# One VectorE reduction for the absolute maximum over four feed-forward blocks

## The edit

The four ScalarE Abs and three VectorE maxima of a batch are replaced by one VectorE `tensor_reduce` that reads `u` with the block index innermost (a step of 256 floats), takes absolute values as it reads, and writes `hm`. `fa` is then free once a block's `u` is written, and ScalarE's wait before the next batch's base changes accordingly. The hand-written orders of all four compute engines are shifted along: which call stands where, with the same calls otherwise.

```diff
             def ffn_bias(d, c):
-                    act.wait_ge(hm_ready.sem, hm_ready.at(d - 1, max(c, 1)))
+                    act.wait_ge(u_ready[c].sem, u_ready[c].at(d - 1))
...
-            def hidden_abs(d, c):
-                act.wait_ge(u_ready[c].sem, u_ready[c].at(d))
-                act.activation(flat(fa[:, c, :, :]), u[d % 2][:, c, :], ACT.Abs).then_inc(abs_ready[c].sem, 1)
...
-            def hidden_max(d, c):
-                for new in (0, 1) if c == 1 else (c,):
-                    dve.wait_ge(abs_ready[new].sem, abs_ready[new].at(d))
-                if c > 1:
-                    dve.wait_ge(hm_ready.sem, hm_ready.at(d, c - 1))
-                elif d:
+            def hidden_max(d):
+                for c in range(FB):
+                    dve.wait_ge(u_ready[c].sem, u_ready[c].at(d))
+                if d:
                     bank_of["MAX", d - 1].wait(dve, ("MAX", d - 1))
-                dve.tensor_tensor(hm[:, :], flat(fa[:, 0, :, :]) if c == 1 else hm[:, :], flat(fa[:, c, :, :]), ALU.max)\
+                dve.tensor_reduce(hm[:, :], u[d % 2][:, :, :].rearrange("p c w -> p w c"), AX.X, ALU.max, apply_absolute_value=True)\
                    .then_inc(hm_ready.sem, 1)
...
             # ScalarE's order, last batch
+            ffn_swish(3, 1)
             ffn_swish(3, 2)
-            ffn_swish(3, 1)
-            hidden_abs(3, 1)
             ffn_swish(3, 0)
-            hidden_abs(3, 0)
-            hidden_abs(3, 2)
             ffn_swish(3, 3)
-            hidden_abs(3, 3)
```

More of the change, by code:

```diff
@@ L345, in build @@
         C3a, C3b = (Chain(f"C3_{t}", last, range(t, t + 1), sem, C_STEPS) for t in range(NT))
-        f_base, f_tap, f_tanh, u_ready, abs_ready = (
-            [sig(f"{n}{c}") for c in range(FB)] for n in ("f_base", "f_tap", "f_tanh", "u_ready", "abs_ready"))
+        f_base, f_tap, f_tanh, u_ready = (
+            [sig(f"{n}{c}") for c in range(FB)] for n in ("f_base", "f_tap", "f_tanh", "u_ready"))
         f_taps = sig("f_taps")
-        hm_ready, scaled, qi_ready = sig("hm_ready", FB - 1), sig("scaled", FB - 1), [sig(f"qi_ready{c}") for c in range(FB)]
+        hm_ready, scaled, qi_ready = sig("hm_ready"), sig("scaled", FB - 1), [sig(f"qi_ready{c}") for c in range(FB)]
         ud_ready, us_ready, um_ready, st3_ready, mv3_ready, rs3_ready, shift_ready = (
@@ L518, in ffn_silu @@
                 pool.tensor_tensor(h, h, flat(fa[:, c, :, :]), ALU.mult).then_inc(u_ready[c].sem, 1)
+            clear_weights()
             setup()
             rms_rsqrt(0)
-            clear_values(0)
             split_xn(0)
             projections_low()
-            clear_weights()
             rms_rsqrt(1)
+            clear_values(0)
+            clear_values(1)
             rms_rsqrt(2)
@@ L533, in _ @@
             memory_mask()
-            clear_values(1)
+            split_xn(2)
             gate_y(0)
@@ L539, in _ @@
             x1_shifted(C0)
+            round_weights(0)
             split_xn(3)
-            split_xn(2)
-            round_weights(0)
             norm_rsqrt(C0, 2)
@@ L555, in _ @@
             value_silu(3, 1)
+            x1_shifted(C1)
             norm_rsqrt(C1, 2)
@@ L816, in _ @@
             conv_bias(0, 0)
+            conv_bias(0, 1)
             rms_squares(3)
-            conv_bias(0, 1)
             head_high(0)
             norm_weight(1)
+            head_high(1)
             norm_weight(3)
+            copy_p(0, 0)
             copy_p(0, 1)
             norm_weight(2)
-            head_high(1)
             head_high(2)
-            copy_p(0, 0)
             head_high(3)
@@ L834, in _ @@
             copy_p(0, 6)
+            copy_p(0, 5)
             copy_p(0, 4)
@@ L839, in _ @@
             place_cum()
+            scaled_output()
             copy_keys(0)
@@ L842, in _ @@
             decay_exp(0, 0)
-            scaled_output()
             decay_exp(0, 1)
             decay_exp(0, 2)
+            decay_exp(0, 3)
             memory_decays()
-            decay_exp(0, 3)
             conv_bias(1, 0)
+            copy_keys(1)
             conv_bias(1, 1)
-            copy_p(1, 1)
             copy_p(1, 0)
             copy_out(C0)
-            copy_keys(1)
+            copy_p(1, 1)
             copy_memory_values(C0)
@@ L856, in _ @@
             value_tanh(1, 1)
+            copy_p(1, 3)
             copy_p(1, 2)
             copy_p(1, 7)
-            copy_p(1, 3)
             copy_p(1, 4)
@@ L870, in _ @@
             second_sum(C0)
+            place_v(1)
             decay_exp(1, 3)
-            place_v(1)
-            copy_p(2, 3)
             conv_bias(2, 0)
             conv_bias(2, 1)
-            copy_p(2, 0)
[L877 to L881, removed]
+            copy_p(2, 3)
+            copy_p(2, 1)
+            copy_p(2, 5)
+            copy_out(C1)
+            copy_p(2, 2)
+            copy_memory_values(C1)
+            copy_p(2, 0)
+            value_tanh(2, 0)
+            conv_bias(3, 0)
+            copy_p(2, 6)
             copy_xq_hi(0)
-            value_tanh(2, 0)
+            copy_p(2, 4)
             value_tanh(2, 1)
-            copy_p(2, 4)
             copy_p(2, 7)
-            copy_p(2, 6)
             ffn_bias(0, 0)
+            decay_exp(2, 0)
             decay_exp(2, 1)
-            conv_bias(3, 0)
             gate_tanh(2)
-            decay_exp(2, 0)
             ffn_tanh(0, 0)
@@ L899, in _ @@
             conv_bias(3, 1)
+            copy_p(3, 1)
             ffn_tanh(0, 1)
-            copy_p(3, 1)
-            hidden_abs(0, 0)
+            attention_exp(C1)
+            ffn_bias(0, 2)
             value_tanh(3, 0)
-            attention_exp(C1)
             ffn_bias(0, 3)
             copy_weights(C1)
-            ffn_bias(0, 2)
-            value_tanh(3, 1)
             copy_p(3, 0)
+            ffn_tanh(0, 3)
             second_sum(C1)
             ffn_tanh(0, 2)
-            ffn_tanh(0, 3)
-            hidden_abs(0, 1)
+            value_tanh(3, 1)
+            copy_p(3, 3)
+            copy_p(3, 5)
+            copy_p(3, 7)
             copy_p(3, 2)
[L915 to L918, removed]
             copy_out(C2)
             gate_tanh(3)
-            copy_p(3, 7)
             copy_p(3, 4)
             copy_p(3, 6)
+            copy_memory_values(C2)
             decay_exp(3, 0)
-            copy_memory_values(C2)
-            decay_exp(3, 1)
             place_v(3)
             decay_exp(3, 2)
+            decay_exp(3, 1)
             decay_exp(3, 3)
@@ L931, in _ @@
             copy_x1T(C2)
+            ffn_bias(1, 0)
+            ffn_bias(1, 2)
             ffn_bias(1, 1)
-            ffn_bias(1, 0)
             attention_exp(C2)
+            copy_out(C3b)
             copy_out(C3a)
-            ffn_bias(1, 2)
-            copy_out(C3b)
+            ffn_tanh(1, 2)
+            ffn_tanh(1, 1)
             copy_weights(C2)
-            ffn_tanh(1, 1)
+            copy_memory_values(C3a)
+            ffn_bias(1, 3)
             ffn_tanh(1, 0)
-            copy_memory_values(C3a)
-            ffn_tanh(1, 2)
             copy_memory_values(C3b)
             second_sum(C2)
-            ffn_bias(1, 3)
-            hidden_abs(1, 1)
-            hidden_abs(1, 0)
+            ffn_tanh(1, 3)
             copy_x1T(C3a)
-            ffn_tanh(1, 3)
-            hidden_abs(1, 2)
-            hidden_abs(1, 3)
             copy_x1T(C3b)
+            attention_exp(C3b)
             attention_exp(C3a)
-            attention_exp(C3b)
             copy_weights(C3a)
@@ L959, in _ @@
             second_sum(C3b)
+            ffn_bias(2, 1)
+            ffn_bias(2, 0)
+            ffn_bias(2, 2)
             ffn_bias(2, 3)
-            ffn_bias(2, 1)
-            ffn_bias(2, 2)
-            ffn_bias(2, 0)
+            ffn_swish(2, 1)
             ffn_swish(2, 0)
+            copy_xq_hi(3)
             ffn_swish(2, 2)
[L966 to L970, removed]
             ffn_swish(2, 3)
-            hidden_abs(2, 3)
+            ffn_bias(3, 2)
             ffn_bias(3, 1)
-            ffn_bias(3, 2)
             ffn_bias(3, 0)
             ffn_bias(3, 3)
+            ffn_swish(3, 1)
             ffn_swish(3, 2)
-            ffn_swish(3, 1)
-            hidden_abs(3, 1)
             ffn_swish(3, 0)
-            hidden_abs(3, 0)
-            hidden_abs(3, 2)
             ffn_swish(3, 3)
-            hidden_abs(3, 3)
+            last_apply(0)
             last_apply(1)
-            last_apply(0)
             last_apply(2)
@@ L1324, in _ @@
             rms_apply(0)
+            conv_tap(0, 0, 1)
+            rms_apply(1)
             rms_apply(2)
-            rms_apply(1)
-            conv_tap(0, 0, 1)
-            conv_tap(0, 0, 2)
             rms_apply(3)
             head_low(0)
+            conv_tap(0, 0, 2)
+            head_low(1)
             conv_tap(0, 1, 1)
@@ L1352, in _ @@
             conv_tap(1, 0, 3)
+            conv_tap(1, 1, 1)
+            conv_tap(1, 1, 2)
+            context_values(1)
+            conv_tap(1, 1, 3)
```

(310 more changed lines are left out.)

4 lines of the change are left out of this document (removed).

## The program it belongs to

```python
def act_quant(x):
    scale = 127.0 / jnp.clip(jnp.max(jnp.abs(x), axis=-1, keepdims=True), 1e-05)
    return jnp.clip(jnp.round(x * scale), -128, 127) / scale

h = bit_linear(x, w1)                       # 128 -> 512 channels
h = depthwise_conv1d(h.transpose(0, 2, 1), conv_w, conv_b).transpose(0, 2, 1)
h = jax.nn.silu(h)
return bit_linear(h, w2)                    # act_quant(h): one maximum of |h| per token over 512 channels
```

## Where the time went without the edit

| | before |
|---|---|
| median of 3 runs | 154.87 us (153.04 to 156.4) |
| profiled execution | 152.32 us, span 150.5 us on its slowest core |
| TensorE busy | 127.8 us (85%) |
| VectorE busy | 99.8 us (66%) |
| ScalarE busy | 97.8 us (65%) |
| GpSimd busy | 60.8 us (40%) |
| chain that ended last | PE 58%, DVE 15%, ACT 9%, DMA 9% |

### Its profile

The page is one execution under the profiler, slowest core; times in us unless marked ns, Lnnn a source line. Parts: engine busy times, 40 slices in busy tenths (PEclk is TensorE's granted clock), DMA queues, the critical chain, the costliest instruction groups (busy, mean ns, idle before and its releaser), DMA issues.

```text
span 150.5 us, 3639 instructions; the slowest of 8 cores (148.0 to 150.5 us)
## 1 busy us (share of the span) xinstructions
PE 127.8 (85%) x1294; PEld 94.0 (62%) x1294; DVE 99.8 (66%) x338; ACT 97.8 (65%) x254; POOL 60.8 (40%) x107
## 2 busy tenths in 40 slices
PE   0497899879999999999999999999887896598720
PEld 0236899736789955898856998638663672273310
DVE  0205370630769406997457999997799999969980
ACT  5256759949744786544996999245974529868413
POOL 0494000492332694250564094123565548004231
PEclk9999999999999999999999999999999559869996
DMA  6598991000000000000000000000000000000011
GB/s 105 217 251 229 360 320 67 0 0 4 0 4 2 0 0 4 2 4 0 4 0 0 4 2 0 7 0 4 0 0 0 4 0 2 0 0 2 1 69 70
DMA packets 2277, 6.55 MB, mean 44 GB/s; under 512 B 258, under 2 KB 1026, under 8 KB 2132
## 3 DMA queue, kind: packets, MB, share of 16 engines
q1 hardware_dynamic: 2260, 6.33, 13.9%
HBM read 5.81 MB, written 0.52 MB: 42 GB/s over the span
## 4 chain that ended last, share of the span: by engine, by line
PE 58%; DVE 15%; ACT 9%; DMA 9%; issue 3%; SPq 2%; POOL 1%; POOLq 0%; ACTq 0%; DVEq 0%
DMA P<-in_wb 9%; PE pIdle L1600 2%; PE pP L1758 2%; PE pM L1758 2%; DVE fa L1228 2%; ACT P L665 2%; PE pC L1758 2%; SPq L393 2%; DVE u L1276 2%; PE pP L1623 1%; PE pP L1784 1%; PE pP L1743 1%; PE pDEC L1758 1%; PE pA L1771 1%; PE pDEC L1623 1%
## 5 line engine op out<-in xcount | busy, mean ns | idle before, releaser
L1600 PE MATMUL pIdle<-warm_src 128*128 128x512 bf16 x64 | 19.9, 454 | 0.0
L1600 PEld LDWEIGHTS pIdle<-warm_src 128*128 128x128 bf16 x64 | 7.2, 115 | 7.3 <-issue 3.5
L435 POOL TENSOR_TENSOR rs_c<-rs_c,half_pow 128x2 f32<-128x2 f32 (+1 forms) x15 | 10.5, 702 | 1.2
L483 POOL TENSOR_TENSOR Yg<-yd,gT 128x512 f32<-128x512 f32 x4 | 5.1, 1286 | 13.0 <-DVE yd L1100 13.0
L434 POOL TENSOR_SCALAR rs_c<-mv_c 128x2 f32<-128x2 f32 (+1 forms) x15 | 3.2, 216 | 16.1 <-DVE mv_c L1131 15.6
L998 DVE TENSOR_SCALAR xs<-x_s,rstd_a 128x128 f32<-128x128 f32 x8 | 2.4, 429 | 10.5 <-POOL rstd_a L435 10.5
L511 POOL TENSOR_TENSOR fa<-h_taps,fa 128x252 f32<-128x252 f32 x8 | 5.4, 677 | 8.5 <-ACT h_taps L772 8.1
L806 ACT ACTIVATE x_s<-xs,shift_d,rs_d 128x128 f32<-128x128 f32 x8 | 3.4, 484 | 6.0 <-DVE shift_d L1321 6.0
L464 POOL TENSOR_SCALAR later_s<-later_s,w_scale 128x512 f32<-128x512 f32 x2 | 1.5, 738 | 14.2 <-DVE w_scale L1045 14.2
L665 ACT ACTIVATE P<-pP 128x512 f32<-128x512 f32 x9 | 5.4, 602 | 2.6 <-PE pP L1625 2.6
L475 POOL TENSOR_SCALAR vT<-vT 128x256 f32<-128x256 f32 x8 | 3.4, 426 | 8.7 <-ACT vT L693 8.7
(11 more groups left out here) (527 smaller groups left out, 492.2 us busy)
## 6 DMA issues: line engine op xcount, KB each, us to landing
later_s<-in_later SPq DMA_DIRECT2D x1, 1417.5 KB, 17.2
P<-in_wc SPq DMA_DIRECT2D x2, 512.0 KB, 9.5
P<-in_wb SPq DMA_DIRECT2D x2, 512.0 KB, 11.4
bf_s<-in_bf SPq DMA_DIRECT2D x1, 544.0 KB, 14.5
ctxT<-in_ctx_t SPq DMA_DIRECT2D x1, 512.0 KB, 17.9
out_x<-x_s SPq DMA_DIRECT2D x4, 128.0 KB, 1.9
x_s<-in_x SPq DMA_DIRECT2D x1, 384.0 KB, 6.5
wvg<-in_w_vg SPq DMA_DIRECT2D x1, 256.0 KB, 5.8
```

Of the source, the lines that this page charges most:

```text
L435: return pool.tensor_tensor(dst, dst, half_pow[:, 0:dst.shape[-1]], ALU.pow)
L483: pool.tensor_tensor(Yg[n % 2][:, :, :], yd[:, :, :], gT[n % 2][:, :, :], ALU.mult).then_inc(Yg_ready.sem, 1)
L1600: pe.matmul(idle_bank[:, :], warm_src[:, 0:1].broadcast_to([128, 128]), warm_src[:, 0:1].broadcast_to([128, 512]), start=True, stop=True)
```

## A guess before measuring

Prediction: TensorE sets the pace from 75 to 95 us, VectorE from 120 to 130 us; small gains and losses, with unpriced orders, were taken as 0.5 us off: 154.87 - 0.5, about 154.4 us, range 152.2 to 157.4 us.

## Measured

Run time went up by 1.4%.

The changed kernel is slower: 155.74 us median against 153.19 us, both of 20 runs; the ratio is 1.0136 (95% interval 1.0106 to 1.0166), so about 2.1 us were lost, which is within 2% but clear of the noise. Some executions fall into a slower state, and the ratio compares those of the faster state alone, so it is not the quotient of the two medians. Its profiled execution took 154.50 us, with a span of 152.5 us on the slowest core.

What follows compares the result with a forecast made beforehand.

Steps and rivals of the forecast that it cites:

- The direction: Whole kernel: 0.5 us off 154.87 us, about 154.4 us; within 2% at 0.70, slower by over 2% at 0.17.
- The price of the reduction: VectorE, once a batch: about 1.2 us over 1024 elements, from 0.417 us for 256 plus about 1 ns per further element.
- VectorE's sum: VectorE, each batch: maxima of 1.26 us removed, a reduction of about 1.2 us added, so hardly any change.
- The way to slower that was named: VectorE's reduction reads values 256 elements apart; at twice the time it costs 2.3 us, kernel about 157.8 us; chance a quarter.
- Batch 0's maximum: From 75 to 95 us TensorE is busy for all 20 us, so ScalarE or VectorE time saved only fills waits.
- ScalarE's 6.4 us: Sixteen Abs removed from ScalarE, 6.4 us in all, said to lie mostly off the path.
- The last batch: At the very end: up to 0.4 us won before the last Silu, about 0.25 us lost after it to the whole reduction.
- The other orders: Other shifted orders of calls: not priced from the rows, taken into the 0.5 us off the kernel.

## Review

### Why the prediction was wrong

**The direction.** The forecast was 0.5 us below the time before; the kernel became 1.36% slower. The main cause is the step of 256 values (1 KB) between the four values that the reduction compares. With it one reduction takes 1.94 us; with the same 1024 values read in memory order (a maximum over other values, for the timing alone) and nothing else changed, it takes 1.22 us and the kernel goes from a ratio of 1.0136 to 0.9904 against the kernel before. The shifted orders are not the cause: with the orders of before, the reduction with the step gave 1.0233 (1.013 to 1.0336). With three maxima in place of the reduction, which leave the absolute value out, the changed kernel took 0.9951 of the time before. That 155.74 us still lies inside the range of 152.2 to 157.4 us is in part luck: the forecast counted from 154.87 us, the median of three runs, and 20 runs of the same kernel gave 153.19 us.

**The price of the reduction** is the step that failed. It was extrapolated to 1.2 us from a reduction over 256 values that lie side by side. For neighbours that was right (1.22 us measured). The changed kernel reads other addresses, for which no row of before stood, and there it takes 1.94 us, against about 1.26 us for the three maxima in three of the batches. VectorE's sum was thus said to hardly move, and it grew by 2.2 us, from 5.6 to 7.8 us: about 0.65 us in each of three batches, and 0.22 us in batch 0, where the three maxima of before took 1.80 us and not 1.26 us. (Eight of the twelve maxima took the 0.42 us that the sum had for all; the other four took 0.55 us in the mean.) The way to slower that was named, reads with a step at twice the price, was the mechanism that came, with about 1.6 times the price. It had been given a quarter, though its 157.8 us lay above the range; and its 2.3 us for a reduction should be 2.4 us, twice 1.2 us, from which the 157.8 us come. The Trainium skill, SBUF — State Buffer, section "Door 1: The DMA port swizzle", says that lines in SBUF have 16 bytes, that at least two hits on a line are needed to hide its latency, and that a read which goes to another line each time pays. By that rule, the trace agrees: a step of 8 bytes took 1.22 us, of 32 bytes 1.96 us, of 1024 bytes 1.92 us.

**Where it counts.** Batch 0's maximum was called free, since TensorE was busy for all of the stretch from 75 to 95 us. That does not hold for time that is added: in the changed kernel TensorE is busy 19.49 to 19.55 us of that stretch, by core, and 20.00 us on all cores with the short reduction, and on core 0 the second product of batch 0 starts at 102.79 us in place of 101.99 us. Between these two kernels the last VectorE instruction of core 0 starts at 148.19 us and at 145.46 us: 2.73 us apart, which is four times 0.7 us and not three. On that core the granted clock was the same from 110 to 140 us (0.89). Counted from the start of the first reduction, the end moves by 2.3 to 2.9 us on seven cores and by 3.95 us on core 3, the slowest of the changed kernel. From 130 to 140 us the mean granted clock of that core was 0.66, so it ran in part at the lower of the two levels of 1.2 and 2.4 GHz, after ten us in which TensorE was busy 7.96 us. Thirteen keep-warm products, which TensorE runs to fill its idle time, took 4.46 us there, against 3.00 us on core 1, and the last transposes of the maxima waited 0.88 us behind them.

**ScalarE's 6.4 us** of absolute values were said to lie mostly off the path. The measurement fits this but does not show it by itself. In the orders of before, with the absolute values gone and a reduction of 1.21 us, which is no longer than the maxima, the kernel was not faster but 0.85% slower (1.005 to 1.0121). That kernel also starts a batch's maximum only when all four blocks are there, and a gain could be hidden behind this.

**The last batch.** Up to 0.4 us was to be won before the last Silu and about 0.25 us lost after it. The Abs in front of the Silu went, but from the end of the Silu to the maximum it took 2.1 us in place of 0.94 us on the slowest cores of the two profiles: a loss of 1.2 us.

**The other orders** went into the 0.5 us, unpriced. They were worth more: with the short reduction and without the absolute values on ScalarE, the ratio is 1.0085 in the old orders and 0.9904 in the new, 1.8%. The change thus hides a gain under a larger loss. Which of the many moved calls brings the gain was not tried.

### What to carry to other kernels

One instruction in place of seven is cheaper only if its reads are: price a reduction by the step of its innermost index, not by its count of values alone. Where the values of a group lie more than a few bytes apart, passes over whole rows can win; here three maxima in a row (1.35 us, without the absolute value) beat one reduction (1.9 us) and wrote three times as much, in three of the four batches. In batch 0 the same three took 2.13 us, no less than the reduction, so a length read in one stage need not hold in another. And where VectorE is full, its extra time passes on whole: four reductions of 0.7 us more moved the end of a core by 2.73 us.

### What was not expected of the hardware

- The penalty does not grow with the step: 8 values apart (32 bytes) cost 1.96 us, 256 values (1 KB) 1.92 us. A step of 2 values cost nothing, 1.22 us, like neighbours. A step of exactly 16 bytes was not measured.
- The absolute value inside a reduction is free: 1.92 us with it and 1.90 us without.
- A longer VectorE instruction cost the kernel its whole length, even in batch 0, where TensorE had no idle time before. The four reductions got shorter by 2.9 us in all, and the end of seven cores, counted from the first reduction, came 2.3 to 2.9 us earlier. The ratios fell by 2.3%, about 3.6 us; by the intervals of the two ratios, this is not clearly more than 2.9 us.
- A maximum of two tensors is not always 0.42 us long: in batch 0 it took 0.96 us in the kernel before, on every core, while GpSimd worked on two tensors of the same size. Why was not tried.
